# Causal attention with a gated output on one core: nine even probability pieces per head instead of ten, query order set once, constant exponential scale, gate through tanh

## The diff under test

The pieces become nine of exactly four tiles, which need not be neighbours, nor in one half of the queries. `QH` and `QL` are written with the 64 even queries of each tile ahead of the 64 odd ones, so the products with V take contiguous weights and no tile of zeros is left; the normalisation of `z` becomes four operations on quarters, which move rows between partition halves. The maxima are scaled so that a third extra contraction row can carry the logarithm of the gain; the exponential then has a constant scale and no bias vector. The chain that bounded the weights for the old per-pair scale (`w_prod`, `w_bound`) is gone; V's scale goes into its weights. The gate's sigmoid is made of a tanh and a copy that adds 1 on ACT and a product on POOL. All tables of times are new.

```diff
-PIECES = [[(0, 0, 4)], [(1, 1, 3)], [(3, 3, 1), (2, 2, 2)],
-          [(0, 4, 4)], [(1, 4, 4)], [(2, 4, 4)], [(3, 4, 4)], [(4, 4, 4)], [(5, 5, 3)], [(7, 7, 1), (6, 6, 2)]]
+PIECES = [[(0, 0, 4)], [(3, 3, 1), (1, 1, 3)], [(2, 2, 2), (0, 4, 2)],
+          [(1, 4, 4)], [(2, 4, 4)], [(3, 4, 4)], [(4, 4, 4)], [(6, 6, 2), (0, 6, 2)], [(7, 7, 1), (5, 5, 3)]]
...
+        def in_tiles(ap):
+            return ap.rearrange("p (t a two) -> p t a two", t=4, two=2)
+        def evens_first(ap):
+            return ap.rearrange("p (t two a) -> p t a two", t=4, two=2)
...
 (ACT, score)
-                    inc(nc.scalar.activation(probs[:, n % SLOTS, 0:cols], score_ps[n % 2][:, 0:cols], ACT.Exp,
-                                             bias=ln_gain[:, 0:1], scale=score_scale[:, u % HP:u % HP + 1]), probs_ready)
+                    inc(nc.scalar.activation(probs[:, (u * 2 * NPC + n) % SLOTS, 0:cols], score_ps[n % 2][:, 0:cols], ACT.Exp, scale=1.0 / SCALE), probs_ready)
...
 (ACT, v1)
-                    inc(nc.scalar.activation(V1[:, par, n, :, 0:D], by_head(turn_bank(("v", u, n))[:, :]), ACT.Copy,
-                                             scale=v_scale[:, 0:1]), v1_ready)
+                    inc(nc.scalar.activation(V1[:, par, n, :, 0:D], by_head(turn_bank(("v", u, n))[:, :]), ACT.Copy), v1_ready)
...
 (ACT, qk)
-                    inc(nc.scalar.activation((QH, KH)[which][:, half * HALF:(half + 1) * HALF], turn_bank(turn)[:, :],
-                                             ACT.Identity, bias=b_all[:, which, u % HP:u % HP + 1]), hi_ready)
+                    to, ps = (QH, KH)[which][:, half * HALF:(half + 1) * HALF], turn_bank(turn)[:, :]
+                    if which == 0:
+                        to, ps = evens_first(to), in_tiles(ps)
+                    inc(nc.scalar.activation(to, ps, ACT.Identity, bias=b_all[:, which, u % HP:u % HP + 1]), hi_ready)
...
 (gate: g_low, g_exp, g_den, g_div go)
+                elif kind == "g_tanh":
+                    wait(act, g_y_ready, u, 1)
+                    wait(act, gate_set, u, 0)
+                    inc(nc.scalar.activation(g_tanh[:, :], gate_sb[:, par, :], ACT.Tanh, scale=0.5), g_tanh_ready)
+                    wait(act, g_tanh_ready, u, 1)
+                    inc(nc.scalar.activation(g_tanh[:, :], g_tanh[:, :], ACT.Copy, bias=1.0), g_tanh_ready)
...
 (DVE, start)
-                nc.vector.memset(KB[D:D + 2, par, :, :], MAX_UNIT).then_inc(s["fixed_ready"], 1)
+                nc.vector.memset(KB[D:D + 3, par, :, :], MAX_UNIT).then_inc(s["fixed_ready"], 1)
+                nc.vector.memset(QB[D:D + 3, par, :, :], SCALE * math.log(GAIN) / MAX_UNIT).then_inc(s["fixed_ready"], 1)
...
 (DVE, z)
-                ins = nc.vector.tensor_tensor(
-                    out=z[:, h, 2 * half:2 * half + 2, :].rearrange("p t (c d) -> p (t c) d", c=2), in0=ps[:, :, 0:D],
-                    in1=rden[:, half, :].unsqueeze(2).to_broadcast([P, 4, D]), op=ALU.mult)
+                for odd in range(2):
+                    rows = slice(odd * D, (odd + 1) * D)
+                    for below in range(2):
+                        ins = nc.vector.tensor_tensor(
+                            out=z[below * D:(below + 1) * D, h, 2 * half:2 * half + 2, odd * D:(odd + 1) * D],
+                            in0=ps[rows, below:4:2, 0:D],
+                            in1=rden[rows, half, below:4:2].unsqueeze(2).to_broadcast([D, 2, D]), op=ALU.mult)
...
 (DVE, qk_lo: for Q, one operation on the even and one on the odd queries instead of one on all)
+                    if which == 0:
+                        parts = [(evens_first(to)[:, :, :, odd], in_tiles(ps)[:, :, :, odd], evens_first(hi)[:, :, :, odd])
+                                 for odd in range(2)]
...
 (PE, pv)
-                                cols = slice(at + odd, at + 2 * P, 2)
-                                hi, lo = p_hi[:, n % PART_SLOTS, cols], p_lo[:, n % PART_SLOTS, cols]
...
+                        for t in range(s0, s0 + w):
+                            hi, lo = p_hi[:, (u * 2 * NPC + n) % PART_SLOTS, at:at + P], p_lo[:, (u * 2 * NPC + n) % PART_SLOTS, at:at + P]
+                            dst = z_ps[t // 4][:, t % 4 * (D + 1):(t % 4 + 1) * (D + 1)]
+                            products = [(hi, v1), (hi, v2), (lo, v1)]
```

More of the change, by code:

```diff
@@ L25 @@
 LOW = -3.0e38
-PIECES = [[(0, 0, 4)], [(1, 1, 3)], [(3, 3, 1), (2, 2, 2)],
-          [(0, 4, 4)], [(1, 4, 4)], [(2, 4, 4)], [(3, 4, 4)], [(4, 4, 4)], [(5, 5, 3)], [(7, 7, 1), (6, 6, 2)]]
-assert all(s0 % 2 == 0 or n == 0 for piece in PIECES for n, (_, s0, _) in enumerate(piece))
+PIECES = [[(0, 0, 4)], [(3, 3, 1), (1, 1, 3)], [(2, 2, 2), (0, 4, 2)],
+          [(1, 4, 4)], [(2, 4, 4)], [(3, 4, 4)], [(4, 4, 4)], [(6, 6, 2), (0, 6, 2)], [(7, 7, 1), (5, 5, 3)]]
+TAKEN = [(k, j, t) for k, piece in enumerate(PIECES) for j, s0, w in piece for t in range(s0, s0 + w)]
+assert sorted((j, t) for _, j, t in TAKEN) == [(j, t) for j in range(8) for t in range(j, 8)]
 NPC = len(PIECES)
-FIRST_OF, LAST_OF = {0: 0, 1: 3}, {0: 2, 1: 9}
+FIRST_OF = [min(k for k, _, t in TAKEN if t // 4 == half) for half in range(2)]
+LAST_OF = [max(k for k, _, t in TAKEN if t // 4 == half) for half in range(2)]
+LAST_KEYS = {t: max((k, at, j) for at, (k, j, x) in enumerate(TAKEN) if x == t)[2] for t in range(T)}
 MASKED = [k for k in range(NPC) if any(j == s for j, s, _ in PIECES[k])]
@@ L43 @@
 TINY = 1.0e-34
-TINY_ROW = 1.0e-15
+TINY_ROW = 1.0e-12
 GAIN = 32.0
-G_LOW = -87.0
 UNITS = B * HP
@@ L55 @@
 LAST = UNITS - 1
-QK_TOP = 2.0 ** 10
-MAX_UNIT = 2.0 ** 12
+MAX_UNIT = 2.0 ** 8
 WHICH = (1, 1, 0, 0)
@@ L72 @@
[L72 to L76, removed]
+        "score": (0.3, 0.3, 1.17, 2.41, 3.28, 3.67, 5.21, 7.21, 7.92, 8.93, 9.52, 11.04, 12.95, 13.82, 14.31, 15.04,
+            15.06, 16.77),
+        "pv": (5.23, 6.88, 7.58, 8.68, 9.24, 11.42, 13.2, 13.38, 13.84, 14.58, 15.02, 15.1, 17.63, 19.1, 19.28,
+            20.27, 22.03, 22.18),
+        "max": (-9.59, -9.59, -8.96, -8.49, -8.28, -7.86, -7.16, -6.62, -5.41, -4.86, -4.74, -4.37, -4.23, -3.51,
+            -3.51, -2.29, -0.19, 0.4, 1.1, 1.21, 1.85, 1.89, 2.15, 3.12),
@@ L77 @@
+        "maxT": (-3.21, 4.74),
+        "qk": (-19.55, -19.3, -14.82, -14.77),
+        "zT": (18.32, 26.2),
+        "proj": (28.05,),
+        "gate": (24.12,),
     },
     "act": {
[L79 to L82, removed]
@@ L83 @@
-        "qk": (-20.8, -19.38, -15.39, -14.51),
-        "zT_copy": (18.65, 26.3),
-        "g_exp": (24.19,),
+        "score": (-0.78, 1.02, 1.47, 1.9, 3.49, 3.66, 4.04, 8.54, 9.42, 10.29, 11.5, 13.45, 13.94, 15.09, 15.09,
+            15.4, 15.66, 16.42),
+        "split": (1.11, 1.86, 2.94, 3.5, 3.87, 5.73, 9.46, 10.95, 11.15, 11.84, 14.54, 14.61, 14.77, 15.14, 15.14,
+            17.05, 17.45, 19.09),
+        "qk": (-20.23, -19.6, -15.64, -15.64),
+        "zT_copy": (17.85, 27.99),
+        "g_tanh": (28.14,),
@@ L86 @@
     },
     "dve": {
[L88 to L95, removed]
+        "max": (-9.19, -9.1, -8.05, -7.72, -7.68, -6.41, -6.29, -5.78, -5.42, -4.9, -4.14, -4.08, -3.78, -2.03,
+            -1.15, -1.08, -0.43, -0.19, -0.05, 0.07, 0.18, 0.28, 0.53, 0.71),
@@ L96 @@
+        "qk_lo": (-18.44, -18.42, -16.66, -16.19),
+        "z": (8.7, 14.66, 17.5, 21.26),
+        "neg_max": (-1.47, 2.06),
+        "g_y": (22.75,),
+        "out": (29.66,),
     },
     "pool": {
[L98 to L105, removed]
+        "score": (-0.86, -0.51, 0.07, 1.47, 4.5, 7.31, 9.16, 11.61, 11.61, 12.77, 13.04, 13.64, 13.64, 15.25, 15.25,
+            15.8, 16.15, 16.15),
+        "split": (-0.07, 1.8, 1.83, 6.38, 6.38, 10.83, 12.36, 12.85, 13.02, 14.42, 14.91, 14.91, 15.48, 15.48, 15.86,
+            16.49, 17.25, 17.68),
+        "g_silu": (30.61,),
+        "out": (38.5,),
     },
     "sp": {
-        "qk": (-28.1, -18.61, -14.03, -11.63),
@@ L109 @@
-        "neg_max": (-4.35, 7.52),
-        "out": (54.46,),
-        "lo": (-27.72, -14.52, -8.73, -8.73),
+        "qk": (-22.19, -22.19, -19.79, -19.79),
+        "neg_max": (-4.82, -1.72),
+        "out": (37.76,),
+        "lo": (-22.87, -20.91, -18.7, -11.84),
     },
@@ L116 @@
     "pe": {
-        "v": (8.16, 8.19),
+        "v": (5.1, 6.2),
     },
     "act": {
-        "v1": (6.5, 8.71),
+        "v1": (3.72, 4.96),
     },
     "dve": {
-        "v2": (7.51, 9.35),
+        "v2": (8.2, 8.2),
     },
@@ L167 @@
[L167 to L173, removed]
@@ L174 @@
-    "sp": [(-35.88, "w", 0, 0), (-19.38, "w", 1, 0), (19.59, "w", 2, 0), (46.57, "w", 3, 0), (52.3, "w", 4, 0),
-        (62.6, "w", 5, 0), (98.85, "w", 6, 0), (153.98, "w", 7, 0), (-9.64, "neg_max0", 0, 0)],
[14 rows of a table added]
+        (363.22, "xT", 0, 7), (-104.17, "w_scale", 0, 0), (-31.77, "w_scale", 1, 0),
+        (-13.92, "w_scale", 2, 0), (22.3, "w_scale", 3, 0), (42.26, "w_scale", 4, 0),
+        (54.36, "w_scale", 5, 0), (79.1, "w_scale", 6, 0), (101.26, "w_scale", 7, 0)],
[10 rows of a table added]
```

(185 more changed lines are left out.)

61 lines of the change are left out of this document (17 added, 44 removed), and 48 rows, old and new, of the table ONCE.

## The program it belongs to

```python
def _L0_attn_ref(x, Wq, bq, Wk, bk, Wv, bv, proj):
    scale = jnp.sqrt(jnp.asarray(dh, x.dtype))
    q = jnp.einsum('bse,hde->bhsd', x, Wq) + bq[None, :, None, :]
    k = jnp.einsum('bse,hde->bhsd', x, Wk) + bk[None, :, None, :]
    v = jnp.einsum('bse,hde->bhsd', x, Wv) + bv[None, :, None, :]
    scores = jnp.einsum('bhsd,bhtd->bhst', q, k) / scale
    scores = jnp.where(causal[None, None], -jnp.inf, scores)
    att = jax.nn.softmax(scores, axis=-1) / scale
    z = jnp.einsum('bhst,bhtd->bhsd', att, v)
    z = z.reshape(b, s, h * dh)
    return z @ proj

xn = _layernorm(x, axis=-1)
s = _L0_attn_ref(xn, ...)
g = _silu(_L0_ffn_ref(xn, ...))
x = x + s * g
```

## Baseline

| | |
|---|---|
| time, median of 3 | 999.02 us (998.81 to 1002.09) |
| profiled execution: its time, its span | 994.6 us, 992.9 us |
| PE busy | 921.3 us (93%) |
| ACT busy | 904.9 us (91%) |
| POOL busy | 878.8 us (89%) |
| DVE busy | 726.1 us (73%) |
| exponentials `probs` (ACT) | 640, 466.9 us |
| `p_hi` copies (ACT) | 640, 365.9 us; 648 ns with 512 columns, 553 ns with 384 |
| `p_lo` subtractions (POOL) | 640, 671.1 us; 918 ns with 384 columns |
| weight loads of the products with V (PEld) | 7,680, 515.0 us |
| `g_low`, `g_den` (POOL); `g_div` (DVE) | 32 of each, 17.1, 17.2; 30.2 us |
| `KB` fills at the start (DVE) | 2, 1,765 ns each |
| granted clock of PE | 0.99 of full speed |

### Profiler output for the unedited kernel

One profiled execution on the slowest core, in us unless ns is written; L12 is line 12 of the kernel. 1 busy time (PEld: TensorE's weight loads), 2 busy tenths in 40 slices (PEclk: granted clock), 3 DMA queues, 4 the chain that ended last, 5 costly groups with the idle time before them and its releaser, 6 DMA issues.

```text
span 992.9 us, 32073 instructions
## 1 busy us (share of the span) xinstructions
PE 921.3 (93%) x11578; PEld 652.6 (66%) x11578; DVE 726.1 (73%) x2173; ACT 904.9 (91%) x1683; POOL 878.8 (89%) x1236
## 2 busy tenths in 40 slices
PE   3799997999999998999999999899999999999996
PEld 2467665676667666667776666667776676766664
DVE  5888775877777785777787787587777777867661
ACT  1499997999999998999999999799999999999995
POOL 2089999999999999999999899999999999999996
PEclk9999999999999999999999999999999999999997
DMA  4322311222121322121222322122221212222200
GB/s 107 70 69 68 71 39 44 68 69 64 43 64 46 80 68 69 36 66 43 63 68 69 90 55 48 36 69 69 69 65 43 64 43 63 69 68 69 68 6 6
DMA packets 50941, 59.12 MB, mean 60 GB/s; under 512 B 13648, under 2 KB 26208, under 8 KB 50784
## 3 DMA queue, kind: packets, MB, share of 16 engines
q1 hardware_dynamic: 50784, 57.08, 24.6%
HBM read 4.36 MB, written 2.10 MB: 7 GB/s over the span
## 4 chain that ended last, share of the span: by engine, by line
PE 55%; ACT 13%; issue 10%; POOL 9%; DVE 6%; DMA 4%; SPq 3%; ACTq 0%; POOLq 0%; DVEq 0%
PE bank L965 14%; PE bank L934 9%; PE bank L989 8%; PE bank L935 8%; ACT probs L594 6%; POOL p_lo L517 5%; ACT p_hi L605 5%; PE bank L907 4%; PE bank L1024 3%; PE bank L909 3%; PE bank L908 3%; DMA QA<-QH 3%; PE bank L1018 2%; DVE bank L716 2%; SPq L433 2%
## 5 line engine op out<-in xcount | busy, mean ns | idle before, releaser
L517 POOL TENSOR_TENSOR p_lo<-probs,p_hi 128x512 f16<-128x512 f32 (+1 forms) x640 | 671.1, 1066 | 16.9 <-ACT p_hi L605 6.3
L594 ACT ACTIVATE probs<-bank,ln_gain,score_scale 128x512 f32<-128x512 f32 (+1 forms) x640 | 466.9, 753 | 24.8 <-PE bank L935 12.3
L605 ACT ACTIVATE p_hi<-probs 128x512 f16<-128x512 f32 (+1 forms) x640 | 365.9, 610 | 15.0 <-POOL probs L577 14.5
L965 PEld LDWEIGHTS bank<-V,p_hi 128*128 128x128 f16 x5120 | 279.5, 98 | 73.5 <-POOL p_lo L517 7.5
L965 PE MATMUL bank<-V,p_hi 128*128 128x65 f16 (+1 forms) x5120 | 297.1, 194 | 6.3 <-POOL p_lo L517 6.3
L965 PE MATMUL bank<-V,p_lo 128*128 128x65 f16 x2560 | 282.7, 194 | 0.0
L716 DVE CUSTOM_DVE_ANT_0 bank<-bank,causal 128x128 f32<-128x128 f32 (+3 forms) x512 | 248.4, 499 | 37.5 <-PE bank L989 25.6
L934 PE MATMUL bank<-QA,KA 128*128 128x512 f16 (+3 forms) x768 | 239.3, 329 | 24.9 <-ACT probs L594 19.5
L935 PE MATMUL bank<-QB,KB 66*128 66x512 f16 (+3 forms) x768 | 244.4, 328 | 0.0
L965 PEld LDWEIGHTS bank<-V,p_lo 128*128 128x128 f16 x2560 | 235.5, 98 | 0.0
L989 PE MATMUL bank<-KA,QA 128*128 128x512 f16 (+3 forms) x768 | 216.5, 330 | 11.4 <-DMA QA<-QH 9.3
(11 more groups left out here) (128 smaller groups left out, 1070.5 us busy)
## 6 DMA issues: line engine op xcount, KB each, us to landing
QA<-QH SPq DMA_DIRECT2D x128, 128.0 KB, 2.3
KA<-KH SPq DMA_DIRECT2D x64, 128.0 KB, 2.3
KB<-KH SPq DMA_DIRECT2D x64, 128.0 KB, 2.3
KA<-KL SPq DMA_DIRECT2D x64, 128.0 KB, 2.3
QB<-QL SPq DMA_DIRECT2D x64, 128.0 KB, 2.4
out_dram<-out_sb SPq DMA_DIRECT2D x32, 64.0 KB, 1.9
QB<-neg_max SPq DMA_DIRECT2D x126, 2.0 KB
x_sb<-in_L_attn_x_dram SPq DMA_DIRECT2D x3, 512.0 KB, 4.6
```

The costliest lines, as they stand in the source:

```text
L517: inc(pool.tensor_tensor(out=p_lo[:, n % PART_SLOTS, P:P + cols], in0=probs[:, n % SLOTS, 0:cols], in1=p_hi[:, n % PART_SLOTS, P:P + cols] ...
L594: inc(nc.scalar.activation(probs[:, n % SLOTS, 0:cols], score_ps[n % 2][:, 0:cols], ACT.Exp, bias=ln_gain[:, 0:1], scale=score_scale[:, u ...
L605: inc(nc.scalar.activation(p_hi[:, n % PART_SLOTS, P:P + cols], probs[:, n % SLOTS, 0:cols], ACT.Copy), p_hi_ready)
L965: last = mm(dst if v.shape[-1] == D + 1 else dst[:, 0:D], p, v, start=first, stop=x == len(products) - 1 and (j == i or j == i + 1), skip_ ...
```

## Forecast, written ahead of the run

It took POOL as the limit: 832 us busy, 45 us idle at both ends and 40 to 60 us of waits make about 930 us, plus 3 to 6 us outside the span. Forecast 935 us, between 908 and 963.

## Measured

Slower: a run takes 7.5% more time than it did.

The changed kernel takes 1,075.78 us (median of 4, 1,070.83 to 1,079.05) against 998.91 us: 1.075 times the time before, 95% interval 1.072 to 1.078. The profiled execution took 1,070.83 us, with a span of 1,069.1 us.

A forecast was written before the change was run, and what follows sets the result against it.

The forecast's parts named there:

- it priced `QH` at its old cost: ACT's write of QH: the prediction gave no term for it in the sum taking ACT to near 800 us.
- ACT would gain about 105 us elsewhere: ACT: fewer pieces 25 us, copies 17, exponentials without vectors about 75, tanh and copy +11; falls to near 800 us.
- POOL would then limit, at 832 us: POOL: `p_lo` gives back 10 us, `g_low` and `g_den` 34; falls from 879 to about 832 us and limits.
- PE would lose about 50 us: PE: 768 of 7,680 products with V go, about 50 us at the 67 ns of its weight loads.
- the four `z` operations would not matter to the time: DVE: quarters add up to 95 us, less 30 us of `g_div`: near 795 us, not the limit.
- The prediction's rival for a slower kernel: `z` operations hold accumulator banks longer, DVE and POOL slow each other, units wait on DVE: about 1,010 us; slower, chance 0.03.

## Afterwards

### Why the prediction was wrong

It forecast 935 us, between 908 and 963, and the kernel took 1,075.78.

**The step that failed: it priced `QH` at its old cost.** The prediction added up what the change saves on ScalarE (ACT), to near 800 us, and put no term for `QH` into that sum, though `QH` would be written evens first by one instruction that alternates between two places 64 fp16 elements apart. That instruction took 727 ns before and 2,696 after, 64 times. As the two of a pair overlap, ACT's busy time with them grew from 46.5 to 156.2 us, 110 us more, and ACT was busy 908.6 us. With the same instruction walking in the order of its write addresses, the read from PSUM stepping by two instead, it took 689 ns, and the otherwise unchanged new kernel 943.06 us. With the scattered order alone put into the kernel before, that went from 998.93 to 1,153.99 us. The scattered write is the cause of the measured slowdown: it costs the new kernel 133 us, while the rest of the change together is worth 56 us (998.93 - 943.06). Those 943.06 us are 8 us from the forecast, so the missing term accounts for nearly all of the error.

The diff showed it: the innermost dimension of the output pattern, `two`, has a step of 64 elements. The Trainium skill, in "Advanced Engine Details and Errata", section "SBUF Cachelines", says that accesses run at full rate when they stay in the same 16-byte line of SBUF and pay when each one goes to another line. The runs agree in direction: a hop of 128 bytes at every element took 2,696 ns, a step of 4 bytes, by which four elements share such a line, 839 ns, and no gap 689 ns. By that rule the step of 4 bytes should run at full rate; here it took 150 ns more than no gap. Whether leaving the line is what costs, or the length of the hop, or going back and forth, was not tested apart.

**Why a long instruction costs more than its length.** ACT's busy time differs by 111 us between the new kernel and the one with the contiguous write, the times by 133 us. The two `QH` instructions of one pair stand together in ACT's fixed order. In a stretch of the new kernel's timeline they hold ACT for 4.88 us. POOL runs out of work for 3.54 us and PE for 2.75 us, and over 5 us around the point where PE resumes its granted clock averages 0.66. What part of the 22 us is waiting and what part is clock stays open.

**That ACT would gain about 105 us elsewhere, and fall to near 800: the total came out, in part by luck.** With the contiguous write ACT was busy 798.0 us (904.9 before). But the exponential without its scale and bias vectors went from 793 to 598 ns, 195 ns less where 130 to 160 were forecast. Count times mean, the exponentials fell by 138 us, where 100 were forecast (25 for fewer pieces, 75 for the vectors), and all of ACT's instructions by 175. The busy time fell by only 107, because the records overlap, and less so after the change; the forecast did not have that. So an undersized saving and an overlap left out nearly cancelled. The `p_hi` copies fell from 365.9 to 345.3 us, 21 where 17 were forecast. The gate cost ACT 9 us more where 11 were forecast, and the trace has one table load, as before. The Trainium skill, in "ScalarE: Activation LUTs", section "What ACT_TABLE_LOAD costs", gives about 93 ns for each per-partition pointer operand; two make an estimate of 186 ns, and the 195 ns of the exponential agree roughly. The copy of V, which lost one such operand, fell by more, from 762 to 613 ns.

**That POOL would then limit, at 832 us: its busy time is right, that it sets the time is not shown.** It was busy 831.9 us in the new kernel and 829.7 with the contiguous write. In a stretch of 200 us of that kernel POOL was busy 189.0 us and ACT 183.4, where the kernel before had POOL at 186.3 and ACT at 196.2. But PE was busy 197.0 us there, latencies included, and taking 86.5 us of work from DVE saved 17 us of time while POOL's busy time stayed (827.0). POOL was thus not the only limit. The forecast gave POOL 85 to 105 us of idle time in the span; with the contiguous write it had 108.

**That PE would lose about 50 us: near.** PE has 768 products with V fewer. The weight loads of all products with V fell from 515.0 to 473.6 us, 41 us, when the write was contiguous, and PE's busy time from 921.3 to 874.9 us.

**That the four `z` operations would not matter to the time: too low.** They took 289 ns each, as forecast (292), so DVE rose to 801.5 us. With one operation in their place the kernel with the contiguous write went from 943.06 to 925.74 us: they cost 17 us, though DVE was busy 85% of the span. PE's weight loads waited 17.4 us for the transfer of the maxima, which DVE makes, and 3.1 us with the one operation. The prediction's rival for a slower kernel, that units would wait on DVE, thus exists at a small price, but it is not what made the kernel slower.

### What to carry to other kernels

When a change permutes data inside an instruction that already runs, write out the innermost step of its output and its input, in bytes, and price it as a new instruction: the same element count cost four times as much here. If the permutation can be walked in the order of the writes, with the step on the PSUM read, do that; it was free here (689 ns, against 688 for the same instruction without a step). A long instruction on one engine of a tightly coupled pipeline can cost more than its own time: here 111 us more busy time of ACT came with 133 us, and in the old kernel 115 with 155. So look at what the others do while it runs.

### What the runs showed of the hardware beyond what was expected

- ScalarE, 128x512, fp32 from PSUM to fp16 in SBUF, bias vector: 689 ns with a contiguous write and a PSUM read that steps by two fp32; 839 ns with a write that steps by 4 bytes; 2,696 ns with a write that hops 128 bytes at every element.
- The same instruction with a contiguous read and write (`KH`) took 688 ns: stepping by two fp32 in the PSUM read cost nothing.
- ScalarE instructions of one kernel overlap in their records: count times mean adds up to 1,110 us in the kernel before, where ACT is busy 904.9 us, and to 934 where it is busy 798.0. A saving in the mean of one instruction is therefore not all a saving in busy time.
- VectorE: a quarter of `z`, 64 partitions by 128 columns, took 289 ns, against 425 ns for 128 by 256. Four quarters cost 2.7 times the whole.
- VectorE read `QH` and wrote `QL` in two 256-column operations at 477 ns each where the PSUM read steps by two, against 751 ns for one of 512 columns.
